# Two layers of graph network and experts in one kernel: projection group by group, attention's division in the output phase, and the gated layer's blend a step sooner

**Profiler page.** How to read it: one execution, slowest core, us unless ns; L and a number is a source line. 1 busy time by engine, 2 the same in 40 slices (tenths; PEclk the granted TensorE clock), 3 DMA queues, 4 the chain that set the end, 5 groups by cost and what they waited for, 6 DMA issues and landing times. The chain is left out here.

```text
span 2713.8 us, 50133 instructions
## 1 busy us (share of the span) xinstructions
PE 2124.8 (78%) x10310; PEld 1621.8 (60%) x10311; DVE 1803.2 (66%) x4940; ACT 1123.3 (41%) x2764; POOL 1500.6 (55%) x1275
## 2 busy tenths in 40 slices
PE   4888887887774689999994867888888876579990
PEld 3667555555552466777783445555555554479990
DVE  7678776677766543333728649888898887644446
ACT  2355454444441332222333147777777761113332
POOL 0778888888886006777140047777777740035540
PEclk7777787778876779999995979999999997679995
DMA  8878788788765503222257367777777754622226
GB/s 298 161 125 142 124 136 135 123 124 132 139 99 69 186 1 79 71 49 66 80 81 220 127 192 209 210 211 211 211 211 212 212 153 136 215 73 70 71 64 195
DMA packets 257055, 381.41 MB, mean 141 GB/s; under 512 B 35478, under 2 KB 185413, under 8 KB 256709
## 3 DMA queue, kind: packets, MB, share of 16 engines
q0 software_dynamic: 109808, 194.70, 35.4%
q1 hardware_dynamic: 128021, 155.22, 19.2%
q10 hardware_dynamic: 19136, 30.41, 3.2%
HBM read 264.28 MB, written 115.94 MB: 140 GB/s over the span
## 5 line engine op out<-in xcount | busy, mean ns | idle before, releaser
L1014 POOL DMA_INDIRECT sum_tab<-Vs,spot x416 | 657.7, 1581 | 208.3 <-issue 105.8
L2400 POOL DMA_INDIRECT KV<-kv_tab,iS x448 | 469.4, 1048 | 155.7 <-issue 119.6
L867 PE MATMUL psV<-XN,Bs 128*128 x832 | 322.5, 499 | 138.8 <-issue 130.1
L867 PEld LDWEIGHTS psV<-XN,Bs 128*128 128x128 f32 x832 | 158.4, 231 | 274.8 <-issue 268.8
L2578 PE MATMUL psQ<-Qs,hotT 128*128 x904 | 240.7, 414 | 56.0 <-issue 36.3
L2590 PE MATMUL psO<-msg,hot 128*128 128x264 f32 x896 | 233.2, 405 | 57.2 <-DVE agg L2508 34.5
L2578 PEld LDWEIGHTS psQ<-Qs,hotT 128*128 128x128 f32 x904 | 171.6, 202 | 108.6 <-issue 81.8
L2590 PEld LDWEIGHTS psO<-msg,hot 128*128 128x128 f32 x896 | 168.6, 197 | 110.5 <-issue 85.5
L961 ACT COPY Vs<-psV 128x512 f32<-128x512 f32 x208 | 120.7, 586 | 236.8 <-DMA sum_tab<-Vs,spot 151.0
L1328 POOL DMA_INDIRECT ST<-h_tab,src x192 | 181.8, 947 | 58.5 <-issue 58.5
L1574 PE MATMUL psH<-XNT,W1s 128*128 128x320 f32 x640 | 181.6, 444 | 5.3 <-DMA W2s<-in_L_ffn_W_dram 3.8
(11 more groups left out here) (590 smaller groups left out, 4411.4 us busy)
## 6 DMA issues: line engine op xcount, KB each, us to landing
kb<-key_rows SPq DMA_DIRECT2D x104, 256.0 KB, 4.3
lowB<-low_tab SPq DMA_DIRECT2D x30, 512.0 KB
sum_tab<-zeros ACTq DMA_DIRECT2D x4, 3328.0 KB, 16.6
parts<-sum_tab SPq DMA_DIRECT2D x20, 640.0 KB
ye_tab<-Ye SPq DMA_DIRECT2D x20, 640.0 KB, 3.4
Y<-ye_tab SPq DMA_DIRECT2D x20, 640.0 KB
lowB<-sort_tab SPq DMA_DIRECT2D x23, 384.0 KB
keyB<-sort_tab SPq DMA_DIRECT2D x22, 384.0 KB, 5.6
```

The source lines that it names most:

```text
L867: ins = nc.tensor.matmul(psV[:, r % 2, x, :], Bs[:, q % 2, 2 * h + x, :], XN[:, bass.ds(t, 1), :].rearrange("p a d -> p (a d)"), start=Tru ...
L1014: pool.indirect_dma_start(out=sum_tabs[k], out_offset=bass.IndirectOffsetOnAxis(ap=spot[:, s, u:u + 1], axis=0), in_=Vs[:, j % VR, :], in_ ...
L2400: pool.indirect_dma_start(out=KV[:, s, u, :], out_offset=None, in_=kv_tab, in_offset=bass.IndirectOffsetOnAxis(ap=iS[:, s, u:u + 1], axis= ...
```

**Timings so far.**

- median of three runs: 2716.96 us (2713.73 to 2717.63)
- the profiled execution, device time: 2715.66 us
- its span, first to last instruction: 2713.8 us
- mean granted PE clock: 0.854
- busy in the span: PE 78%, DVE 66%, POOL 55%, ACT 41%
- gated layer's end, last DVE instruction: 1439.76 us
- projection phase, first sum to last evacuation: 1451.01 to 1576.85 us
- attention's last DVE instruction ends: 2259.83 us
- logits laid in the output phase: 2338.06 us

**Reference program.**

```python
def _L0_ffn(x, ...):                        # graph attention that chooses experts
    agg = segment_sum(h[src] * alpha, dst) + b_gat
    scores = layernorm(agg, ln_gamma, ln_beta).reshape(M, HEADS, NUM_EXPERTS).mean(1)
    topk_s, topk_i = top_k(scores, 2)
    w = softmax(topk_s)
    for ei in range(4):                     # all four experts on all rows
        g = where(topk_i == ei, w, 0.0).sum(-1)
        out += g * (gelu(x @ W1[ei] + b1[ei]) @ W2[ei] + b2[ei])
def _L1_gnn(h, ...):                        # attention over the same 50000 edges
    q, k, v = (h @ W_qkv + b_qkv) ...       # 8 heads of 32
    ex = exp(score - mx[dst]);  denom = segment_sum(ex, dst)
    h_new = segment_sum(ex / denom[dst] * v[src], dst)
    return (h_out + h) @ W_out + b_out
x = x + _L0_ffn(_layernorm(x)[None], ...)[0]
x = x + _L1_gnn(_layernorm(x), ...)
```

**Change tried.** It does four things. In the gated layer the blend's Exp moves to the end of step 17 (BLEND_AT = STEPS - 3), the square root to step 18 between the copies of tiles 1 and 2, and the second Exp to the end of step 18 (GATE_AT = STEPS - 2), ahead of the copies of step 19. In the projection phase DVE sums one group ahead instead of two, evacuates group g's tiles in group g, and PE projects group g straight after turning it; SP stores k and v of group g in group g; ACT roots one group ahead. Attention's three last instructions go away; in the output phase DVE makes the reciprocals at the start and multiplies group by group, groups 0 and 1 ahead of `shift(0)`, group 2 after `lay_sums(1)`, groups 3 and 4 after `lay_sums(2)` and `lay_sums(3)`.

```diff
-        STATES_AT, SPREAD_AT, TAILS_AT, OTHERS_AT, BLEND_AT = STEPS - 7, STEPS - 5, STEPS - 4, STEPS - 4, STEPS - 2
+        STATES_AT, SPREAD_AT, TAILS_AT, OTHERS_AT, BLEND_AT, GATE_AT = STEPS - 7, STEPS - 5, STEPS - 4, STEPS - 4, STEPS - 3, STEPS - 2
...
                                 a.copy(Ye[:, n % 2, t, :], psY[:, (n * GT + t) % 2, 0:D]).then_inc(rows_read, 1)
+                                if n == GATE_AT and t == 1:
+
+                                    act.wait_ge(vars_, 1)
+                                    a.activation(var[:, :], var[:, :], ACT.Sqrt, bias=eps_col[:, :], scale=1.0 / F).then_inc(rooted, 1)
+                            if n == GATE_AT:
+
+                                act.wait_ge(garg, 1)
+                                a.activation(e2[:, :], e2[:, :], ACT.Exp).then_inc(gexp, 1)
...
-                        act.wait_ge(vars_, 1)
-                        a.activation(var[:, :], var[:, :], ACT.Sqrt, bias=eps_col[:, :], scale=1.0 / F).then_inc(rooted, 1)
-                        act.wait_ge(garg, 1)
-                        a.activation(e2[:, :], e2[:, :], ACT.Exp).then_inc(gexp, 1)
...
-                            if g:
-                                sp.wait_ge(evacuated, g * GT)
-                                sp.dma_start(table_rows(kv)[:, (g - 1) * GT:g * GT, :], pr[:, (g - 1) % 2, :, :]).then_inc(kv_stored[(g - 1) % 2], 16)
-                        sp.wait_ge(evacuated, NT)
-                        sp.dma_start(table_rows(kv)[:, (NG - 1) * GT:NT, :], pr[:, (NG - 1) % 2, :, :]).then_inc(kv_stored[(NG - 1) % 2], 16)
+                            sp.wait_ge(evacuated, (g + 1) * GT)
+                            sp.dma_start(table_rows(kv)[:, g * GT:(g + 1) * GT, :], pr[:, g % 2, :, :]).then_inc(kv_stored[g % 2], 16)
...
-                        for g in range(2):
-                            for _ in add_experts(g):
-                                pass
+                        for _ in add_experts(0):
+                            pass
...
-                            work = add_experts(g + 2) if g + 2 < NG else iter(())
-                            for i in range(GT):
+                            work = add_experts(g + 1) if g + 1 < NG else iter(())
+                            for t in tiles(g):
                                 for _ in range(PIECE):
                                     next(work, None)
-                                if g:
-                                    evacuate((g - 1) * GT + i)
+                                evacuate(t)
                             assert next(work, 0) == 0
-                        for t in tiles(NG - 1):
-                            evacuate(t)
...
-                                if g:
-                                    project((g - 1) * GT + i)
+                                project(g * GT + i)
                                 if g + 3 < NG:
                                     shift_tile((g + 3) * GT + i)
-                        for t in tiles(NG - 1):
-                            project(t)
...
                         root(0)
-                        root(1)
                         for g in range(NG):
                             lay_rows(g)
                             if g + 3 < NG:
                                 lay_shift(g + 3)
-                            if g + 2 < NG:
-                                root(g + 2)
+                            if g + 1 < NG:
+                                root(g + 1)
...
-                        heads = acc[:, :, :].rearrange("p t (h c) -> p (t h) c", c=C1)
-                        c.seq(v.tensor_scalar(den[:, :], heads[:, :, DH], 1e-30, None, ALU.max))
-                        c.seq(v.reciprocal(den[:, :], den[:, :]))
-                        c.seq(v.tensor_tensor(heads[:, :, 0:DH], heads[:, :, 0:DH], den[:, :].unsqueeze(2).broadcast_to([P, NT * H, DH]), ALU.mult))
...
+                        def scale(g):
+                            heads = agg[:, group(g), :].rearrange("p t (h c) -> p (t h) c", c=DH + 1)[:, :, 0:DH]
+                            v.tensor_tensor(heads, heads, den[:, g * GT * H:(g + 1) * GT * H].unsqueeze(2).broadcast_to([P, GT * H, DH]), ALU.mult).then_inc(scaled, 1)
+
                         def lay_sums(g):
                             dve.wait_ge(xr_in[g % 2], 16 * (g // 2 + 1))
+                            dve.wait_ge(scaled, g + 1)
...
+                        v.tensor_scalar(den[:, :], agg[:, :, :].rearrange("p t (h c) -> p (t h) c", c=DH + 1)[:, :, DH], 1e-30, None, ALU.max).then_inc(weights, 1)
+                        dve.wait_ge(weights, 1)
+                        v.reciprocal(den[:, :], den[:, :]).then_inc(weights, 1)
+                        dve.wait_ge(weights, 2)
+                        scale(0)
+                        scale(1)
                         dve.wait_ge(bo_in, 16)
                         shift(0)
                         lay_sums(0)
                         lay_sums(1)
+                        scale(2)
                         for g in range(NG):
                             if 1 <= g < NG - 1:
                                 lay_sums(g + 1)
+                                if g + 2 < NG:
+                                    scale(g + 2)
```

More of the change, by code:

```diff
@@ L2363, in attention_phase @@
                 iS = sb("iS", [P, 2, GI], I32)
-                den = sb("den", [P, NT * H])
                 psQ, psO, psM = ps("psQ", [P, 2, QU * D]), ps("psO", [P, 2, 512]), ps("psM", [P, 512])
@@ L2750, in finish_phase @@
                 sd, rs = sb("sd", [P, NT]), sb("rs", [P, NT])
+                den = sb("den", [P, NT * H])
+                weights, scaled = sem("weights"), sem("scaled")
                 psT, psO, psX, psP = ps("psT", [P, 2, 512]), ps("psO", [P, 3, 512]), ps("psX", [P, 2, 512]), ps("psP", [P, 512])
```

**After the run.** Run time went down by 0.69%.

The changed kernel took 2697.3 us in the median (2694.35 to 2702.19, four executions) against 2717.3 us for the kernel before (2713.73 to 2718.07, four): a ratio of 0.9931, 95% interval 0.9917 to 0.9946. The forecast was 2699.5 us. So the time is as forecast, but in the profile two of its three parts are not.

What follows compares the result with a forecast made beforehand. Taken as bounds: DVE's wait for ACT's Exp in the gated layer, DVE then PE in the projection, DVE's division after attention. -0.7 - 11.0 - 5.7 = -17.4 us gave 2699.5 us; range 2695.5 to 2705.5.

Steps and rivals of the forecast that it cites:

- Gated layer, -0.7: Gated layer: the end passes from DVE to ACT, PE and SP; 0.7 us saved, bounds -2.7 and +0.4.
- the cold start: Gated layer, step 19: PE's last three tiles run slower after its stop of 4.9 us, costing 2.5 us more.
- ACT needn't wait: Gated layer, end of step 17: DVE is ready at 1399.59, before ACT's copies end at 1401.81, so no wait.
- my 0.1: Gated layer: the earlier blend makes ACT load Gelu's table once more, holding PE by 0.1 us.
- Projection, -11.0: Projection phase: 12.4 us sooner by the new order, less 1.4 for PE's clock; bounds -12.4 and -9.0.
- The exposed root: Projection phase, group 0: the norm waits 3.9 us for ACT's root, which stands behind fifteen lay_shift copies.
- the term of 1.4 us for the clock: Projection phase: PE's clock falls in pauses between groups; one of groups 3 and 4 counted, 1.4 us lost.
- PE colder than I count: Rival, chance 0.20: group 0 +2, groups 3 and 4 cold +1.4, gated layer +1.1, group 2's product +0.5; 2704.5 us.
- Division, -5.7: Attention's end and output phase: 8.65 us taken out, 2.98 put back; bounds -6.5 and -3.8.
- all cover holds: Rival, chance 0.11: PE's clock outlives the pauses; -2.7 - 12.4 - 6.2 = -21.3 us, 2695.7 us.
- The term +2.98: Output phase: division products of groups 3 and 4, ahead of add_rows(1) and add_rows(2), both pass through, +2.98 us.
- The other phases stay as they are.: Loops of attention and of the sparse experts stay as they are; no change in time was priced there.

Runs made afterwards that it cites:

- changed_third: The changed kernel run once more, with no further edit: 2707.17 us, ratio 0.9947 to the kernel before.
- project_only: The kernel before with only the new order of the projection phase: 2708.71 us beside 2719.84 for the kernel before, ratio 0.9962.
- warm: The changed kernel plus idle PE products, whose result nobody reads, in the projection and output phases: 2700.7 us, ratio 0.9941 to the kernel before.
- divide_only: The kernel before with only the division moved into the output phase: 2714.13 us beside 2719.84 for the kernel before, ratio 0.9986.
- best_two: The changed kernel with second Exp behind step 19's copies, penalties' store a step sooner, idle PE products, shifts two groups ahead: 2689.2 us, ratio 0.9896.
- moved: The changed kernel with second Exp behind step 19's copies, penalties' store a step sooner, shifts two groups ahead, scale for groups 2 to 4 on POOL: 2696.1 us.

**Why the forecast was right, and where it was not.**

The time, 2697.3 us against 2699.5, was right, and -15.8 us as the sum of the parts' medians stands against -17.4. Step by step:

- **Gated layer, -0.7; measured -1.6 in the profile, none in the time (+1.1, interval -2.2 to +4.6 us).** Behind the transposes every wait was where it was put: DVE 11.3 us sooner (G's end 9.95 us after the transposes, formerly 21.27), ACT blocked for 6.11 us (forecast 6.3), PE stopped for 4.68 (4.9). Two sizes were off: the cold start cost 7.13 - 5.28 = 1.85 us, not 2.5, and the last store landed in 2.7, not 3.5. My sum ends at 1439.5 with the 3.5, which is -0.3; the step from there to -0.7 was a guess at a shorter landing, and the bounds were worked out without it. Ahead of them one step failed: from "DVE was ready at 1399.59", read in one execution, I took that "ACT needn't wait" for the sooner Exp. It did in seven profiles of eleven, and with Gelu's second load that cost PE 0.3 to 1.4 us, once 3.9, where I had 0.1. In `changed_third` PE ended 1.0 us later than in the first profile, so the cold start varies by that much.
- **The table switch.** The load took 1.28 us and the Exp began 0.02 us after it. The Trainium skill, "ScalarE: Activation LUTs", section "What ACT_TABLE_LOAD costs", has 2.66 us for a switch with its drain; this trace disagrees, in that no drain shows between the load and the Exp behind it, nor ahead of the load (0.02 us after the last copy). Gelu's added load cost PE 0.33 us, nearer to my 0.1 than to the 1.5 that follow from a drain.
- **Projection, -11.0; measured -8.1 in the first profile, -7.5 to -9.4 in the other profiles with the new order and no further edit, and -11.1 us in the time of `project_only` (by the ratio -10.3, -13.9 to -7.1).** Of the five profiles only the one of `project_only` is inside my bounds of -12.4 to -9.0. The exposed root (3.73 us against 3.9) and the distance between warm norms (19.2) were right. The step that failed is the term of 1.4 us for the clock: I counted one cold group of two, and groups 0, 1, 3 and 4 all had clocks of 0.85 to 0.92, and took 0.9, 1.2, 1.1 and 1.3 us more than the forecast's lengths, 4.5 in sum. `warm`, with 1.00 in four groups, has those lengths to 0.5 us. Groups 3 and 4 are cold in every profile of that order without idle products, so both had to be counted; groups 0 and 1 differ from one execution to the next. That is the mechanism of the rival "PE colder than I count", which named groups 0, 3 and 4; group 1 it didn't name. That the time of `project_only` agrees with -11.0 all the same is luck: its profile has -9.4 in the phase, and 1.8 us came between the logits and the end (375.7 to 373.9 us), where I had forecast nothing.
- **Division, -5.7; measured -5.7 us in the time of `divide_only` (by the ratio -3.8, -6.8 to -0.5), and -7.9 to +0.4 in profiles.** Both ends are outside my bounds of -6.5 to -3.8, and the rival "all cover holds" uses a third number, -6.2, for the best case. The 8.65 us are gone, the first stretch is hidden (7.5 to 8.2 us against 7.97), and a `scale` takes 1.44 to 1.50. The term +2.98 fits no profile: where PE's clock was low no longer than in the kernel before's profile, only 0.7 to 1.3 us pass through (`best_two`, `warm`, `divide_only`), since PE catches up: in `divide_only` the first small products come 2.1 us late and the next only 1.3. In the first profile the stretch grew by 9.05. But the old code varies by 4 us there too (70.26 and 74.32), so this growth can't all be put down to `scale`. That the median comes out near my 2.98 is luck.
- **"The other phases stay as they are."** Nearly so in the mean, but for the 1.7 us behind the logits and the wait ahead of the transposes, and not in one execution: the first profile's attention took 671.19 us against 668.28, and the time until the transposes 1413.20 against 1418.49. Across all fourteen profiles here these two vary from 667.3 to 674.5 and from 1413 to 1427 us.

So the total is right partly since errors offset: the stretches that I priced gave 9.3 us in the first pair of profiles, and 4.1 us came from stretches that the change doesn't touch. The medians of the parts alone don't contradict the terms, within intervals of 6 to 7 us; they don't confirm them singly.

**What to carry to other kernels.**

When a wait is taken out of the end of a phase, list every queue that ends near it and move each last piece, not the one engine that the profile names: here DVE, then ACT, then a large store ahead of the last small one, and only with the third step was the stretch 6.6 us shorter. Price work in pieces at both levels of PE's clock, since when it falls decides several microseconds of a stretch and differs from one execution to the next. Judge a term of a few microseconds by many executions of the part alone, and with its interval: one pair of profiles can have the sum right and its terms wrong, and twelve executions here still left 6 to 7 us of interval.

**What the runs showed of the hardware.**

- A busy PE isn't a fast one. In the output phase's last stretch it was busy for 26.67 of 29.00 us in the changed kernel, with 131 products, at a mean clock of 0.66:

```profile
2297.00:2326.00 29.00, 26.67 (x131) 22.49 (x130) 12.39 (x43) 7.70 (x22) 0.00 (x0) 0.66 0.43 151
```

- PE's clock fell there without a pause ahead of it. From 2290.51 to 2299.0 PE did 256-column products, twenty products of 16 columns and then transposes, with no idle time over 0.34 us, and the next rows show the fall (the mean clock is the third number from the end):

```profile
2297.00:2299.00 2.00, 1.67 (x16) 1.46 (x16) 1.86 (x12) 0.55 (x2) 0.00 (x0) 1.00 0.39 143
2299.00:2301.00 2.00, 1.86 (x9) 1.44 (x10) 2.00 (x6) 1.22 (x4) 0.00 (x0) 0.59 0.00 0
2301.00:2303.00 2.00, 1.75 (x8) 0.87 (x7) 0.77 (x1) 1.43 (x4) 0.00 (x0) 0.50 0.85 292
```

- An elementwise product on POOL slows DVE's beside it: 1.48 to 3.62 us for 1280 elements with two inputs in SBUF. The Trainium skill, "SBUF — State Buffer", section "Who interferes with whom", has the two engines share a port pair as an exclusive lock, so that of a DVE instruction with two SBUF inputs and a POOL instruction that reads SBUF the later waits for the whole of the earlier; the rows of `moved` above fit it (5.04 us for two products that take 2.89, beside POOL instructions of 10.73 / 3 = 3.6 us each), without showing the lock itself.
- A store of 29.8 KB was waited for 5.9 us with 1820 KB issued 8.9 us ahead of it on the same queue, and 2.7 us when those were issued a step sooner.
